# Causal mask of transposed attention scores: an integer 0/1 multiply on GpSimd instead of mask products in PSUM

### Which function is being tuned?

```python
# x: (1, 1024, 512); 32 query heads and 8 key/value heads of 16
x = x + layernorm(attention(layernorm(x)))
x = x + layernorm(ffn(layernorm(x)))        # ffn: silu(gate) * up, then down; integer weights with scales
# attention, after rope on q and k, each key/value head used by 4 query heads:
logits = einsum('bhqd,bhkd->bhqk', q, k) * scale
logits = where(causal, logits, finfo.min)   # causal: tril(1024 x 1024)
out = einsum('bhqk,bhkd->bhqd', softmax(logits), v)
```

### What does the change do?

The additive mask that TensorE put into each ST bank (16-row bf16 products, 64 columns each, 8 a group) is left out. Behind each exponential GpSimd multiplies the 64 or 2 x 64 columns of `prob` that lie on the diagonal, seen as int32, by 0 or 1, and the PV steps wait for that multiply. WO_SPLIT 1 to 3 go between the masks of the groups, and the mask constant is loaded as 128x64 int32 with no cast.

```diff
-    pool += [("LATE",), ("GU", 3), ("DOWN",)] + [("WO_SPLIT", h) for h in range(GQ)]
+    pool += [("GU", 3), ("DOWN",), ("WO_SPLIT", 0)]
     def shifted(g, *banks):
         if 0 <= g < NKV:
             pe.extend(("ST", g, b) for b in banks)
-            pe.append(("LATE", g, banks))
             act.extend(("ST", g, b) for b in banks)
+            pool.extend(("MASK", g, b) for b in banks)
...
+        if g % 2 and g // 2 + 1 < GQ:
+            pool.append(("WO_SPLIT", g // 2 + 1))
...
-        late_sb = sb("late_sb", [16, P + QW], BF16)
+        late_sb = sb("late_sb", [P, QW], I32)
...
+        def own_keys(g, b):
+            at = sorted(PROB_AT[b] + valid - ST_FIRST[b] for *_, valid in ST_BANKS[b])
+            step = at[-1] - at[0] if len(at) > 1 else QW
+            columns = prob[:, g % CG, at[0]:at[0] + step * len(at)] if at[0] + step * len(at) <= PROB_AT[SB] else None
...
+            return columns.rearrange("p (n c) -> p n c", c=step)[:, :, 0:QW]
...
-                elif kind == "LATE":
-                    pool.wait_ge(masks_loaded, 48)
-                    nc.gpsimd.tensor_copy(late_sb[:], late_raw[:]).then_inc(late_ready, 1)
+                elif kind == "MASK":
+                    _, g, b = item
+                    if MASK_AT[item] == 0:
+                        pool.wait_ge(masks_loaded, 48)
+                    pool.wait_ge(shifted_read, SHIFTED_AT["ST", g, b] + 1)
+                    own = own_keys(g, b).bitcast(I32)
+                    late = late_sb[:].unsqueeze(1).broadcast_to([P, len(ST_BANKS[b]), QW])
+                    nc.gpsimd.tensor_tensor(own, own, late, ALU.mult).then_inc(masked, 1)
...
-                            op = mm(o[:, col:col + QW * (HB - first)], kT[:, g // 2, P * j:P * (j + 1)], qT[:, g, QW * first:HB * QW], n == 0, False)
+                            op = mm(o[:, col:col + QW * (HB - first)], kT[:, g // 2, P * j:P * (j + 1)], qT[:, g, QW * first:HB * QW], n == 0, n == len(ST_BANKS[b]) - 1)
...
-                elif kind == "LATE":
-                    _, g, banks = item
-                    pe.wait_ge(late_ready, 1)
-                    for b in banks:
-                        o = bank[SHIFTED[SHIFTED_AT["ST", g, b] % 3]]
-                        for n, (_, _, _, valid) in enumerate(ST_BANKS[b]):
-                            op = mm(o[:, valid:valid + QW], late_sb[:, 0:P], late_sb[:, P:P + QW], False, n == len(ST_BANKS[b]) - 1)
-                        op.then_inc(shifted_done, 1)
                 elif kind == "PV":
                     _, u, b = item
-                    pe.wait_ge(shifted_read, SHIFTED_AT["ST", CG * u + CG - 1, b] + 1)
+                    pe.wait_ge(masked, MASK_AT["MASK", CG * u + CG - 1, b] + 1)
```

More of the change, by code:

```diff
@@ L236 @@
 MP_AT = {it: k for k, it in enumerate(it for it in DVE_STEPS if it[0] == "MP")}
+MASK_AT = {it: k for k, it in enumerate(it for it in POOL_STEPS if it[0] == "MASK")}
 FFN = [("GU", 0), ("GU", 1), ("T", 0), ("GU", 2), ("D", 0), ("T", 1), ("GU", 3), ("T", 2), ("D", 1), ("T", 3), ("D", 2), ("D", 3)]
@@ L307, in decoder_layer @@
             xT_lo = sb("xT_lo", [P, 2, HT, P], F32R, st)
-            late_raw = sb("late_raw", [16, P + QW], F32, st)
             q_raw = sb("q_raw", [P, HID], F32, st)
@@ L374, in decoder_layer @@
         s_done, max_ready, mhi_ready, mlo_ready = sem("s_done"), sem("max_ready"), sem("mhi_ready"), sem("mlo_ready")
-        late_ready, shifted_done, shifted_read, pv_done = sem("late_ready"), sem("shifted_done"), sem("shifted_read"), sem("pv_done")
+        shifted_done, shifted_read, masked, pv_done = sem("shifted_done"), sem("shifted_read"), sem("masked"), sem("pv_done")
         o_ready, ot_done, inv_ready, atn_ready = sem("o_ready"), sem("ot_done"), sem("inv_ready"), sem("atn_ready")
@@ L458, in look_at @@
             return w_gu_first[:, a:a + width] if a < first_groups else w_gu_last[:, a - first_groups:a - first_groups + width]
+        def own_keys(g, b):
+            at = sorted(PROB_AT[b] + valid - ST_FIRST[b] for *_, valid in ST_BANKS[b])
+            step = at[-1] - at[0] if len(at) > 1 else QW
+            columns = prob[:, g % CG, at[0]:at[0] + step * len(at)] if at[0] + step * len(at) <= PROB_AT[SB] else None
+            if columns is None:
+                raise ValueError("the columns of a bank run over the end of a group's")
+            return columns.rearrange("p (n c) -> p n c", c=step)[:, :, 0:QW]
         def slow_piece(k):
@@ L487, in _ @@
             load(mask_sb[:, S - 2 * P:S], mask_s, masks_loaded)
-            load(late_raw[:], late_key, masks_loaded)
+            load(late_sb[:], late_key, masks_loaded)
             load(up_sc[:], up_scale, scales_loaded)
@@ L1062, in _ @@
                         for n, (j, first, col, _) in enumerate(ST_BANKS[b]):
-                            op = mm(o[:, col:col + QW * (HB - first)], kT[:, g // 2, P * j:P * (j + 1)], qT[:, g, QW * first:HB * QW], n == 0, False)
-                    if kind == "M":
-                        op.then_inc(shifted_done, 1)
-                elif kind == "LATE":
-                    _, g, banks = item
-                    pe.wait_ge(late_ready, 1)
-                    for b in banks:
-                        o = bank[SHIFTED[SHIFTED_AT["ST", g, b] % 3]]
-                        for n, (_, _, _, valid) in enumerate(ST_BANKS[b]):
-                            op = mm(o[:, valid:valid + QW], late_sb[:, 0:P], late_sb[:, P:P + QW], False, n == len(ST_BANKS[b]) - 1)
-                        op.then_inc(shifted_done, 1)
+                            op = mm(o[:, col:col + QW * (HB - first)], kT[:, g // 2, P * j:P * (j + 1)], qT[:, g, QW * first:HB * QW], n == 0, n == len(ST_BANKS[b]) - 1)
+                    op.then_inc(shifted_done, 1)
                 elif kind == "PV":
                     _, u, b = item
-                    pe.wait_ge(shifted_read, SHIFTED_AT["ST", CG * u + CG - 1, b] + 1)
+                    pe.wait_ge(masked, MASK_AT["MASK", CG * u + CG - 1, b] + 1)
                     if b == 0:
@@ L1192, in _constants @@
     mask_s = np.where(np.arange(2 * P)[None] > CORES * i.reshape(P, 1) + core, -BIG, 0.0).astype(np.float32)
-    late = np.where(np.arange(P)[None] > CORES * np.arange(16)[:, None] + core, -BIG, 0.0)
-    late_key = np.concatenate([late, np.tile(np.eye(16), (1, GQ))], axis=1).astype(np.float32)
+    late = np.where(np.arange(P)[:, None] > CORES * np.arange(16)[None] + core, 0.0, 1.0)
+    late_key = np.tile(late, (1, GQ)).astype(np.int32)
     inv_freq = (np.float32(1.0) / np.float32(10000.0) ** (np.arange(0, HD, 2, dtype=np.float32) / np.float32(HD))).astype(np.float32)
```

### What did one profiled run look like?

One profiled execution on the slowest core, in us unless ns is written; L12 is line 12 of the kernel. 1 busy time (PEld: TensorE's weight loads), 2 busy tenths in 40 slices (PEclk: granted clock), 3 DMA queues, 4 the chain that ended last, 5 costly groups with the idle time before them and its releaser, 6 DMA issues.

```text
span 127.5 us, 2119 instructions; the slowest of 8 cores (125.8 to 127.5 us)
## 1 busy us (share of the span) xinstructions
PE 107.5 (84%) x705; PEld 76.4 (60%) x708; DVE 95.8 (75%) x215; ACT 69.9 (55%) x137; POOL 41.8 (33%) x74
## 2 busy tenths in 40 slices
PE   5758978897976889969999999997994999999910
PEld 2128877886964435647655676644551688889800
DVE  5648799967986999999989589995498243737462
ACT  4143678738669996837853388859770122214100
POOL 7731689898595029940000000000003600000020
PEclk9999999999999999999999999999999999999998
DMA  4999999999999999993000000000000000000002
GB/s 125 228 300 294 307 256 219 303 355 347 324 301 316 308 339 379 324 360 135 0 5 0 0 0 5 0 3 0 5 0 0 5 8 0 0 0 0 0 0 82
DMA packets 3788, 17.95 MB, mean 141 GB/s; under 512 B 688, under 2 KB 1344, under 8 KB 2880
## 3 DMA queue, kind: packets, MB, share of 16 engines
q0 software_dynamic: 720, 11.01, 25.9%
q1 hardware_dynamic: 3056, 6.79, 19.4%
HBM read 17.53 MB, written 0.26 MB: 140 GB/s over the span
## 4 chain that ended last, share of the span: by engine, by line
PE 53%; DVE 25%; DMA 8%; issue 6%; ACT 4%; SPq 2%; DVEq 0%; POOL 0%; ACTq 0%
PE bank L958 29%; PE score L958 17%; DMA x_sb<-x 8%; DVE score L796 6%; DVE stats L722 3%; PE score L974 3%; SPq L474 2%; PE bank L1057 2%; DVE xn L753 2%; DVE wq_lo L762 2%; PE bank L974 2%; DVE m_hl L802 2%; DVE looked_dve L813 2%; DVE xT_lo L780 2%; DVE k_st L776 1%
## 5 line engine op out<-in xcount | busy, mean ns | idle before, releaser
L525 POOL TENSOR_TENSOR rstd<-var_eps,expo 128x1 f32<-128x1 f32 x12 | 8.0, 663 | 68.8 <-DVE var_eps L730 68.8
L796 DVE CUSTOM_DVE_ANT_0 score<-score,mask_sb 128x512 f32<-128x512 f32 (+3 forms) x32 | 25.8, 844 | 2.9 <-PE score L958 2.7
L665 ACT ACTIVATE prob<-bank 128x512 f32<-128x512 f32 (+2 forms) x40 | 20.1, 553 | 7.6 <-PE bank L958 7.1
L958 PE MATMUL score<-kT,qT 128*128 128x512 f32 (+1 forms) x48 | 15.6, 406 | 1.4 <-issue 1.1
L958 PE MATMUL bank<-no_data 128*128 128x512 bf16 x42 | 13.8, 447 | 3.0 <-issue 1.6
L958 PE MATMUL bank<-qT,kT 128*128 128x512 f32 (+3 forms) x64 | 14.8, 324 | 0.3 <-ACT qT L657 0.3
L958 PEld LDWEIGHTS bank<-qT,kT 128*128 128x128 f32 x64 | 10.3, 189 | 4.5 <-ACT prob L665 2.3
L974 PE MATMUL bank<-ident_sb,xn 128*128 128x128 f32 x36 | 6.8, 320 | 5.3 <-DVE xn L753 4.4
L958 PEld LDWEIGHTS score<-kT,qT 128*128 128x128 f32 x48 | 7.3, 188 | 4.7 <-issue 3.9
L678 ACT ACTIVATE looked<-w_gu_first 128x1024 bf16<-128x1024 f32 x9 | 9.5, 1058 | 0.2
L974 PEld LDWEIGHTS bank<-ident_sb,xn 128*128 128x128 f32 x36 | 4.6, 161 | 8.2 <-DVE xn L753 6.4
(11 more groups left out here) (140 smaller groups left out, 244.4 us busy)
## 6 DMA issues: line engine op xcount, KB each, us to landing
w_gu_first<-ffn_gu POOLq DMA_DIRECT2D x3, 2048.0 KB, 13.7
w_down<-ffn_down POOLq DMA_DIRECT2D x1, 3584.0 KB, 21.3
x_sb<-x SPq DMA_DIRECT2D x8, 256.0 KB, 9.7
wq_raw<-w_q SPq DMA_DIRECT2D x1, 1024.0 KB, 8.7
wo_raw<-wo SPq DMA_DIRECT2D x1, 1024.0 KB, 15.0
w_gu_last<-ffn_gu POOLq DMA_DIRECT2D x1, 1024.0 KB, 11.7
gate_sc<-gate_scale SPq DMA_DIRECT2D x1, 896.0 KB, 11.4
wkv_raw<-w_kv SPq DMA_DIRECT2D x1, 512.0 KB, 4.7
```

The costliest lines, as they stand in the source:

```text
L525: nc.gpsimd.tensor_tensor(rstd[:, slot:slot + 1], var_eps[:, slot:slot + 1], expo[:], ALU.pow).then_inc(rstd_ready, 1)
L665: nc.scalar.activation(prob[:, g % CG, PROB_AT[b]:PROB_AT[b + 1]], bank[SHIFTED[turn % 3]][:, ST_FIRST[b]:ST_FIRST[b] + ST_WIDTH[b]], ACT. ...
L796: op = nc.vector.tensor_tensor_reduce(sc, sc, mask_sb[:, S - width:S], 1.0, -3 * BIG, ALU.add, ALU.max, rowmax[:, g, qb:qb + 1])
L958: return nc.tensor.matmul(o, l, r, start=start, stop=stop)
```

### How long did it take before?

| | before |
|---|---|
| median of 3 runs | 129.39 us |
| profiled execution: span of the slowest core | 127.5 us (the cores: 125.8 to 127.5) |
| TensorE (PE) busy | 107.5 us, 84% |
| VectorE (DVE) busy | 95.8 us, 75% |
| ScalarE (ACT) busy | 69.9 us, 55% |
| GpSimd (POOL) busy | 41.8 us, 33% |
| chain of waits, by engine | PE 53%, DVE 25%, DMA 8%, issue 6%, ACT 4% |
| last maxima of the loop, L804 | 79.18 us |
| weight looks on VectorE behind them, L813 | 79.30 to 87.32 us |
| last PV product ends | 88.2 us |

### What happened to the run time?

New time over old: 1.0795, so slower.

| | before | after |
|---|---|---|
| median | 129.54 us (129.17 to 130.78, 5 runs) | 140.12 us (139.15 to 140.25, 5 runs) |
| ratio | | 1.0795, 95% interval 1.0733 to 1.0857 |
| profiled execution, slowest core | 127.5 us | 137.2 us (the cores: 134.2 to 137.2) |
| GpSimd busy | 41.8 us | 65.9 us |
| start of the last maxima, second part | 79.18 us | 74.92 us |

The ratio and its interval leave out one run of the changed kernel (140.25 us), in which the cores of one die ran longer than those of the other.

A forecast was written before the change was run, and what follows sets the result against it. TensorE and VectorE were taken to bound the attention loop together, with masks and looks excluding each other behind it. Terms: 129.4 - 2.2 us gained + 4.1 us lost = 131.3 us, range 127.3 to 133.4.

The forecast's parts named there:

- The step that was right: Behind the last maxima: a GpSimd mask and a VectorE look exclude each other; mask (7,0) comes about 4 us late.
- a delay of about 4 us for the first bank's mask: Behind the last maxima: mask (7,0) comes about 4 us later than TensorE wants it; third and fourth bank's exponentials queue behind.
- a look and a mask were charged 1.6 us together: Behind the last maxima: if look and mask take turns, 1.2 + 0.4 us a mask.
- five masks were counted: From the last maxima on: some eight masks, (6,1) to (7,4), the last five gating the last value products.
- one `wo` split beside a look: Kernel before: GpSimd's wo_lo started with a look and took 2.37 us, 1.15 longer than its fellows; the look kept 1.22.
- The step that failed in size: Behind the last maxima: masks waiting on looks cost 3.5 to 4.5 us, against 2.2 us gained in all.
- the clock was only mentioned: Where TensorE waits: a falling clock would add to the loss; no size given.
- The gain: Mask products removed: 1.7 us up to the last maxima and 0.5 us in the tail, 2.2 us in all.
- The prediction's strongest way to the other side: Behind the loop: masks slip between looks without waiting, nothing gates value products, 127.2 us; faster by over 0.3%: chance 0.29.

### Why the prediction missed: 10.6 us slower, where 1.9 us slower was forecast

The main cause of the measured outcome is two waits of TensorE, each with a fall of its clock to 0.50 behind it: 4.83 us for a GpSimd mask that ran beside VectorE's weight looks, and 5.0 us instead of 1.4 at TensorE's branch. The first was forecast and its clock was not priced; the second was not seen.

The step that was right: behind the last maxima GpSimd's masks and VectorE's looks (instructions that square and reduce the feed-forward weights, with two inputs in SBUF) take turns, and the value products wait for the masks. Seven masks beside the looks took 1.30 to 1.44 us each; the same masks took 0.33 and 0.46 us when the looks were over. The prediction had counted a delay of about 4 us for the first bank's mask; TensorE waited 4.83 us for it. With back-to-back looks that read SBUF once, the wait fell to 0.19 us and the time from 140.1 to 131.4 us. The Trainium skill, "SBUF — State Buffer", section "Who interferes with whom", has the rule: "A DVE instruction with two SBUF inputs contends with a GpSimd instruction that reads SBUF", and a `tensor_reduce` never does. The masks beside either form of look agree with both halves of it.

That the delay came out near the forecast is in part luck, as two slips in it cancelled. A look and a mask were charged 1.6 us together, and the looks started only 1.3 us apart (1.15 in the kernel before). In return, five masks were counted from the last maxima up to the one that TensorE wants first, and it was the sixth behind the start of the looks. The prediction did not count the `wo` split that the change puts in front of these masks, on which GpSimd was busy until 74.6 us, 0.6 us before the looks began; without it perhaps one mask more would have been done by then, some 1.3 us (an estimate from the pace beside the looks, which no run tested). The prediction had read the contest from one `wo` split beside a look in the kernel before, 2.37 us where its fellows took 1.26 to 1.29; that is 1.1 us longer, not the 1.15 it gave.

The step that failed in size: the loss in this tail was counted at 3.5 to 4.5 us of wait and 0.5 us of products saved, and the clock was only mentioned. Measured from the last maxima to the copy of the value products it cost 6.67 us net. The wait is 4.83. The rest of the loss is the clock, at 0.50 after it: the first eight value products took 1.94 us instead of 1.07, three score products 1.06 instead of 0.65, the last 56 value products 4.33 instead of 3.23, together 2.4 us. Against that stand 0.5 us of removed mask products, and 4.83 + 2.4 - 0.5 is the 6.7 us measured. On the whole kernel, looks that leave GpSimd alone are worth 6.8 us (133.1 to 126.3 us, in the kernel whose branch wait is gone) or 8.7 us (140.1 to 131.4 us, in the one that still has it).

The step that was missing: the sum had no term for code. The 64 products that the change takes out are 128 instructions of TensorE, a weight load and a product each: the traces show 593 of either ahead of TensorE's branch before, and 529 after. The wait at the branch grew from 1.4 to 5.0 us on the slowest core, a 16 KB load of code falls into it, and the clock was at 0.50 behind it. Adding 128 short instructions ahead of the branch took the changed kernel from 140.1 to 133.1 us and its wait to 1.4 us. The same edit took the kernel before from 129.1 to 134.5 us and its wait to 5.1 us. So the wait at the branch and its clock cost 5.1 us (131.4 against 126.3 us, both with looks of one read) to 5.4 us where they stand alone, and 7.1 us in the changed kernel as it was. The two losses alone, 6.8 and 5.1 us, make 11.9 of the 13.8 us between 126.3 and 140.1 us. In the changed kernel the slowest core shows 0.81 through most of the feed-forward part (0.81 from 116 us on), and from the branch on it takes 32.4 us, where the run without the load takes 28.9; another core of the same kernel, at 1.00 from 114 us, takes 31 us. The 0.81 stands on all of cores 0 to 3 and on none of cores 4 to 7, and in no trace of a kernel with one of the two waits mended. That the two falls of the clock make the third one is argued, not shown. The Trainium skill, "Runtime: NRT & Kernel Launch", section "Instruction fetch mechanics", says that code comes in blocks of 16 KiB, 256 instructions, that two of them are held, and that a taken branch to a target outside the window waits for a DMA. The trace agrees on the size (seven transfers, 0.11 MB). The window fits too, by an estimate from the 256 instructions that the Trainium skill gives there. Counted by TensorE's records, waits included, the branch is instruction 1,293 in the kernel before and 1,165 in the changed one, 1,293 and 1,421 once 128 instructions are added to the changed kernel and to the kernel before. The target lies some 360 further on, as the code that the branch skips holds 173 products. The last transfer ahead of the branch started near instruction 1,240 in the kernel before. With block limits every 256 instructions from there, the target is one block ahead in the kernels that wait 1.4 to 1.6 us, and two ahead in those that wait over 4.

The gain was counted too low. From the first to the last maxima, the kernel before takes 31.1 to 32.8 us over its eight cores, the changed one 28.2 to 29.2: about 3 us, where 1.7 were forecast. Of this, 1.4 us lie between the sixth and seventh maxima on every core (5.58 to 4.21 us), where VectorE had been waiting for TensorE. On the slowest core of either kernel another 1.6 us lie between the first two maxima (3.16 to 1.60 us); there the kernel before shows GpSimd's `wo` split running beside VectorE's small steps (one of them took 1.20 us instead of 0.17), and the changed kernel has moved three of the four splits away. The cores differ in that stretch, from 1.6 to 3.2 us before and from 1.6 to 2.4 after, and that the moved splits shorten it is argued, not shown. With 0.5 us in the tail the gain is some 3.5 us in the profiled executions; with both waits mended the changed kernel measured 126.3 us against 129.1, which is 2.8 us.

The prediction's strongest way to the other side, masks that slip in between the looks without waiting, did not happen: seven looks let seven masks through.

### What carries over to other kernels?

Before work moves to GpSimd, look at what VectorE runs beside it: here back-to-back instructions with two SBUF inputs turned masks of 0.3 to 0.5 us into ones of 1.3 to 1.4 us, and where TensorE waited for them, 4.83 us of wait cost another 2.4 us in lowered clock. In this kernel, with its branch at run time, the count of TensorE's instructions was a hidden parameter: removing 128 of them ahead of the branch cost more (5.1 to 7.1 us) than they had taken, so compare the wait at the branch in both traces first, and test by adding cheap instructions. Two variants of such a kernel are only compared fairly when that wait is the same in both.

### What did the runs show of the hardware that was not expected?

An int32 multiply on GpSimd took 0.33 us for 128x64 and 0.46 us for 128x128, the same as the kernel before's f32 product of 128x128 at 0.47. In the contest with the looks the two sides lose unequally: the looks went from 1.22 to 1.21 to 1.47 us, the masks from 0.33 and 0.46 to up to 1.44 us. Beside a VectorE instruction with one SBUF input and an SBUF output (`xT_lo`, 0.69 us) GpSimd's products of 128x64 kept their 0.32 us. The long wait at TensorE's branch, with a 16 KB code transfer in it, costs 2.8 to 3.7 us of waiting, and about 2 us more through the clock behind it: from the branch on 30.7 and 30.9 us in the runs that had this wait alone, 28.7 and 28.9 us without it.
